# GpSimd rounds the sigmoid in a gate product and makes the floats of a quantised FFN, whose second bias becomes a matrix product

**Profile.** How to read it: one execution, slowest core, us unless ns; L and a number is a source line. 1 busy time by engine, 2 the same in 40 slices (tenths; PEclk the granted TensorE clock), 3 DMA queues, 4 the chain that set the end, 5 groups by cost and what they waited for, 6 DMA issues and landing times. The chain is left out here.

```text
span 1684.5 us, 26733 instructions; the slowest of 8 cores (1675.9 to 1684.5 us)
## 1 busy us (share of the span) xinstructions
PE 1419.1 (84%) x9602; PEld 936.0 (56%) x9602; DVE 1266.9 (75%) x2305; ACT 930.0 (55%) x1491; POOL 471.7 (28%) x548
## 2 busy tenths in 40 slices
PE   7888897999999799959977569996986799766698
PEld 5677675455443244448865357874434587534455
DVE  4888887799799979957768548887897865584643
ACT  4566674777478768886824534442863343266231
POOL 4766762000000000013340137776373001004100
PEclk8899999999999899979989889998997898999799
DMA  6442221333355456678858576662700000000000
GB/s 190 132 132 64 64 76 38 151 151 125 125 163 177 163 186 200 175 256 278 301 183 263 172 185 190 192 190 72 237 1 26 14 14 2 0 1 25 1 1 26
DMA packets 107011, 208.15 MB, mean 124 GB/s; under 512 B 14208, under 2 KB 51968, under 8 KB 105856
## 3 DMA queue, kind: packets, MB, share of 16 engines
q1 hardware_dynamic: 106880, 206.45, 38.5%
HBM read 132.94 MB, written 73.40 MB: 122 GB/s over the span
## 5 line engine op out<-in xcount | busy, mean ns | idle before, releaser
L1061 PE MATMUL q4b_ps_u<-X,wuT_high 128*128 128x512 f16 x384 | 115.7, 383 | 6.2 <-PEq L72 2.5
L1061 PE MATMUL q4c_ps_u<-X,wuT_high 128*128 128x512 f16 x384 | 114.7, 380 | 0.8 <-PEq L72 0.8
L1061 PE MATMUL q4a_ps_g<-X,wgT_high 128*128 128x512 f16 x384 | 114.6, 380 | 0.0
L1611 PE MATMUL q4d_ps_d<-wdT_high,uq 128*128 128x256 f16 x384 | 66.8, 279 | 16.1 <-DVE uq L1556 16.1
L2062 ACT ACTIVATE mlstm_E<-mlstm_ps_a 128x512 f32<-128x512 f32 x96 | 57.2, 596 | 39.3 <-PE mlstm_ps_a L2000 26.4
L276 PE MATMUL att_ps_o<-uq 128*128 128x256 f16 x384 | 52.8, 292 | 27.9 <-issue 27.9
L2129 DVE TENSOR_TENSOR mlstm_C<-mlstm_ps_qk,mlstm_E 128x512 f32<-128x512 f32 x96 | 65.3, 681 | 12.2 <-PE mlstm_ps_qk L2021 9.5
L1061 PE MATMUL q4b_ps_u<-X,wuT_low 128*128 128x512 f16 x192 | 73.5, 383 | 0.0
L1061 PE MATMUL q4c_ps_u<-X,wuT_low 128*128 128x512 f16 x192 | 73.1, 381 | 0.0
L1061 PE MATMUL q4a_ps_g<-X,wgT_low 128*128 128x512 f16 x192 | 72.8, 379 | 0.0
L1528 POOL TENSOR_TENSOR q4d_vp<-q4d_ctx,q4d_vmean 128x256 f32<-128x256 f32 x64 | 45.1, 726 | 89.5 <-DMA values<-q4d_vp 68.9
(11 more groups left out here) (693 smaller groups left out, 4469.6 us busy)
## 6 DMA issues: line engine op xcount, KB each, us to landing
units<-q4a_gate SPq DMA_DIRECT2D x24, 512.0 KB, 2.7
q4b_gate<-units SPq DMA_DIRECT2D x24, 512.0 KB, 4.1
units<-q4b_gate SPq DMA_DIRECT2D x24, 512.0 KB, 4.9
q4c_prod<-units SPq DMA_DIRECT2D x24, 512.0 KB, 4.2
units<-q4c_prod SPq DMA_DIRECT2D x24, 512.0 KB, 4.9
q4d_o<-units SPq DMA_DIRECT2D x24, 512.0 KB, 7.4
values<-q4d_vp SPq DMA_DIRECT2D x32, 260.0 KB, 4.6
mlstm_va<-values SPq DMA_DIRECT2D x32, 260.0 KB, 3.7
```

What stands on the lines that cost most here:

```text
L1061: mm = nc.tensor.matmul(out[:, b * TB:(b + 1) * TB], weights[:, h * H0 + j * P:h * H0 + (j + 1) * P], xp[:, (part * DH + h) * TB:(part * D ...
L1611: mm = nc.tensor.matmul(ps_d[c % BANKS][:, j * D:(j + 1) * D], part_of(c * HQ4 + h // 2, o)[:, h % 2 * TB + j * P:h % 2 * TB + (j + 1) * P ...
```

**Timings so far.**

| what | before |
|---|---|
| median of 3 runs | 1685.84 us |
| the profiled execution: its time, its span | 1686.18 us, 1684.5 us (slowest core; the others from 1675.9) |
| busy over the span: PE, DVE, ACT, POOL | 1419.1, 1266.9, 930.0, 471.7 us |
| gate product, 456 to 594 us: PE, DVE, ACT, POOL busy | 122.45, 136.52, 108.01, 0.00 of 138.00 us, granted clock 0.95 |
| the next stage (output product), 600 to 726 us: the same | 122.94, 111.58, 103.09, 0.00 of 126.00 us, granted clock 0.99 |
| layer 1 hidden, 1180 to 1260 us: the same | 71.69, 72.66, 60.90, 45.26 of 80.00 us, granted clock 0.97 |
| layer 1 down, 1260 to 1286 us: the same | 17.81, 21.52, 6.90, 9.42 of 26.00 us, granted clock 0.80 |

**Task.**

```python
# layer 0 (16-bit activations; act_qdq scales by max|x| / 32767, rounds, clips)
up = act_qdq(x @ lpbq_dequant(w_up).T)
gate = act_qdq(x @ lpbq_dequant(w_gate).T)
sig = fixed_qdq_u16(jax.nn.sigmoid(gate))   # clip(round(65536 * s), 0, 65535) / 65536
gate = act_qdq(gate * sig)
o = act_qdq(gate * up)
return o @ lpbq_dequant(w_down).T
# layer 1 (8-bit activations; xq is clip(round(x / s), 0, 255) * s with s = max(x) / 255)
def quant_linear(x, w, b):
    xq, s_in = quant_act_uint8(x)
    wq, s_w = quant_weight_int8_perchannel(w)
    bq = quant_bias_int32(b, s_in, s_w)     # round(b / (s_in * s_w)) * (s_in * s_w)
    return jnp.einsum('btd,fd->btf', xq, wq) + bq
h = jax.nn.relu(quant_linear(x, w1, b1))
return quant_linear(h, w2, b2)
```

**Modification.** In the gate product GpSimd makes the sigmoid's integers, in place and in float32, in two passes with two operations each: times 65536 plus 2^23, then the smaller of that and 2^23 + 65535, minus 2^23. VectorE multiplies the int16 gate by these floats; the gate's integers have four buffers instead of two. In layer 1's hidden stage ScalarE writes unsigned bytes, and GpSimd copies them to bfloat16; its clipping at zero of the running maximum has a second operation. In the down stage the bias row is no longer copied, multiplied and added to x by GpSimd: four float32 products of a matrix of ones with the bias' diagonal, 512 columns wide, start the sums in PSUM, and some idle products fill TensorE's waits ahead of them.

```diff
--- before.py
+++ after.py
@@ -1229,15 +1229,15 @@
     with Phase(k, "q4b") as ph:
         xT = [x_space(k, c).bitcast(F16) for c in range(NT)]
         ring = [ph.sb(f"gate{i}", [P, UW]) for i in range(RING)]
-        gq = [ph.sb(f"gq{i}", [P, UW], I16) for i in range(2)]
-        sq = [ph.sb(f"sq{i}", [P, UW], U16) for i in range(2)]
+        GQ = 4
+        gq = [ph.sb(f"gq{i}", [P, UW], I16) for i in range(GQ)]
         ps_u = [ph.ps(f"ps_u{i}", [P, UW]) for i in range(BANKS)]
         part, every, top, top_sig = (ph.sb(n, [P, 1]) for n in ("part", "every", "top", "top_sig"))
         top_gq, top_sq = ph.sb("top_gq", [P, 1], I16), ph.sb("top_sq", [P, 1], U16)
         part_ready, every_ready, step, top_step, top_sig_ready = (
             ph.sem(n) for n in ("part_ready", "every_ready", "scale_step", "top_step", "top_sig_ready"))
-        u_done, u_read, gq_ready, sig_ready, sq_ready, prod_ready = (
-            ph.sem(n) for n in ("up_done", "up_read", "gq_ready", "sig_ready", "sq_ready", "prod_ready"))
+        u_done, u_read, gq_ready, sig_ready, sig_rounded, sq_ready, prod_ready = (
+            ph.sem(n) for n in ("up_done", "up_read", "gq_ready", "sig_ready", "sig_rounded", "sq_ready", "prod_ready"))
         g_loaded, prod_stored = ([ph.sem(f"{n}{i}") for i in range(RING)] for n in ("g_loaded", "prod_stored"))
         STEPS = 5
 
@@ -1276,8 +1276,25 @@
 
             @block.gpsimd
             def _(pool):
+                ROUND = 2.0 ** 23
+
+                def sigmoid_rounded(t):
+
+                    pool.wait_ge(sig_ready, t + 1)
+                    home = unit_home(k, ring, t)
+                    pool.tensor_scalar(home, home, 65536.0, ROUND, ALU.mult, ALU.add).then_inc(sig_rounded, 1)
+
+                def sigmoid_integers(t):
+
+                    pool.wait_ge(sig_rounded, t + 1)
+                    home = unit_home(k, ring, t)
+                    pool.tensor_scalar(home, home, ROUND + 65535.0, ROUND, ALU.min, ALU.subtract).then_inc(sq_ready, 1)
+
                 pool.wait_ge(part_ready, 1)
                 nc.gpsimd.partition_all_reduce(every[:, :], part[:, :], P, bass.bass_isa.ReduceOp.max).then_inc(every_ready, 1)
+                for t in range(LAST):
+                    sigmoid_rounded(t)
+                    sigmoid_integers(t)
 
             @block.scalar
             def _(act):
@@ -1285,12 +1302,12 @@
                     if streamed(t // HQ4):
                         at = stream_index(t)
                         act.wait_ge(g_loaded[at % RING], 16 * (at // RING + 1))
-                    wait(act, prod_ready, t - 1)
-                    nc.scalar.activation(gq[t % 2][:, :], unit_home(k, ring, t), ACT.Identity, scale=k.col("gate_mult")).then_inc(gq_ready, 1)
+                    wait(act, prod_ready, t + 1 - GQ)
+                    nc.scalar.activation(gq[t % GQ][:, :], unit_home(k, ring, t), ACT.Identity, scale=k.col("gate_mult")).then_inc(gq_ready, 1)
 
                 def sigmoid(t):
                     act.wait_ge(gq_ready, t + 1)
-                    nc.scalar.activation(unit_home(k, ring, t), gq[t % 2][:, :], ACT.Sigmoid, scale=k.col("gate_scale")).then_inc(sig_ready, 1)
+                    nc.scalar.activation(unit_home(k, ring, t), gq[t % GQ][:, :], ACT.Sigmoid, scale=k.col("gate_scale")).then_inc(sig_ready, 1)
 
                 act.wait_ge(step, STEPS)
                 integers(0)
@@ -1309,14 +1326,9 @@
                     dve.wait_ge(u_done, t + 1)
                     v.tensor_reduce(cols(k.umax, t, 1), ps_u[t % BANKS][:, :], AX.X, ALU.max, apply_absolute_value=True).then_inc(u_read, 1)
 
-                def sigmoid_integers(t):
-                    dve.wait_ge(sig_ready, t + 1)
-                    wait(dve, prod_ready, t - 1)
-                    v.tensor_scalar(sq[t % 2][:, :], unit_home(k, ring, t), 65536.0, None, ALU.mult).then_inc(sq_ready, 1)
-
                 def product(t):
                     dve.wait_ge(sq_ready, t + 1)
-                    v.tensor_tensor_reduce(unit_home(k, ring, t), gq[t % 2][:, :], sq[t % 2][:, :], -1.0, 0.0, ALU.mult, ALU.max,
+                    v.tensor_tensor_reduce(unit_home(k, ring, t), gq[t % GQ][:, :], unit_home(k, ring, t), -1.0, 0.0, ALU.mult, ALU.max,
                                            accum_out=cols(k.pmax, t, 1)).then_inc(prod_ready, 1)
 
                 v.tensor_reduce(part[:, :], k.gmax[:, 0:LAST], AX.X, ALU.max).then_inc(part_ready, 1)
@@ -1333,7 +1345,6 @@
                 dve.wait_ge(step, STEPS)
                 v.tensor_scalar(top_gq[:, :], top[:, :], k.col("gate_mult"), None, ALU.mult).then_inc(top_step, 1)
                 for t in range(LAST):
-                    sigmoid_integers(t)
                     if t + AHEAD < LAST:
                         up_max(t + AHEAD)
                     product(t)
@@ -2192,7 +2203,7 @@
     PAIRS, SLOTS, HELD = FC // 2, 3, 2
     with Phase(k, "q8a") as ph:
         unit, shift = ph.sb("unit", [P, k.NC]), ph.sb("shift", [P, k.NC])
-        xq, xb = ([ph.sb(f"{n}{i}", [P, CT * D], d) for i in range(2)] for n, d in (("xq", I16), ("xb", BF16)))
+        xq, xb = ([ph.sb(f"{n}{i}", [P, CT * D], d) for i in range(2)] for n, d in (("xq", U8), ("xb", BF16)))
         xqT = [ph.sb(f"xqT{i}", [P, DH * TB], BF16) for i in range(3)]
         held = [ph.sb(f"held{i}", [P, 2 * TB]) for i in range(HELD)]
         most, more = ph.sb("most", [P, 2 * TB]), ph.sb("more", [P, 2 * TB])
@@ -2297,36 +2308,39 @@
 
             @block.gpsimd
             def _(pool):
+                def floats(n):
+
+                    pool.wait_ge(xq_ready, (n + 1) * CT)
+                    wait(pool, turned, n - 1)
+                    pool.tensor_copy(xb[n % 2][:, :], xq[n % 2][:, :]).then_inc(xb_ready, 1)
+
+                for n in range(4):
+                    floats(n)
                 for n in range(1, LAST, 2):
+                    if n + 3 < NT:
+                        floats(n + 3)
                     i = n // 2
                     pool.wait_ge(h_copied, i + 1)
                     if i:
                         wait(pool, most_ready, i - 1)
                         pool.tensor_tensor(more[:, :], held[i % HELD][:, :], most[:, :], ALU.subtract).then_inc(more_ready, 1)
+                    if n + 4 < NT:
+                        floats(n + 4)
                     if i:
                         pool.wait_ge(more_ready, i)
-                        pool.tensor_scalar(more[:, :], more[:, :], 0.0, None, ALU.max).then_inc(more_cut, 1)
+                        pool.tensor_scalar(more[:, :], more[:, :], 3.0e38, 0.0, ALU.min, ALU.max).then_inc(more_cut, 1)
                         pool.wait_ge(more_cut, i)
                         pool.tensor_tensor(most[:, :], most[:, :], more[:, :], ALU.add).then_inc(most_ready, 1)
 
             @block.vector
             def _(dve):
                 v = nc.vector
-
-                def floats(n):
-
-                    dve.wait_ge(xq_ready, (n + 1) * CT)
-                    wait(dve, turned, n - 1)
-                    v.tensor_scalar(xb[n % 2][:, :], xq[n % 2][:, :], 0.0, 255.0, ALU.max, ALU.min).then_inc(xb_ready, 1)
-
                 v.memset(k.hmax[:, :], -3.0e38).then_inc(filled, 1)
                 v.tensor_scalar(unit[:, :], k.rstd[:, 0:k.NC], k.col("x_mult"), None, ALU.mult).then_inc(unit_ready, 1)
                 dve.wait_ge(unit_ready, 1)
                 v.scalar_tensor_tensor(out=shift[:, :], in0=k.mean[:, 0:k.NC], scalar=-1.0, in1=unit[:, :], op0=ALU.mult,
                                        op1=ALU.mult).then_inc(unit_ready, 1)
                 dve.wait_ge(filled, 1)
-                floats(0)
-                floats(1)
                 for n in range(NT):
                     for p in range(PAIRS):
                         if pooled(n, p):
@@ -2338,10 +2352,6 @@
                         else:
                             dve.wait_ge(h_done, n * PAIRS + p + 1)
                         v.tensor_reduce(best[:, 2 * p:2 * p + 2, n], src, AX.X, ALU.max).then_inc(h_reduced, 1)
-                        if n == 0 and p == 0:
-                            floats(2)
-                    if n + 3 < NT:
-                        floats(n + 3)
                     if n == NT - 1:
                         dve.wait_ge(most_ready, LAST // 2 - 1)
                         v.tensor_reduce(best[:, FC - 2:FC, 1], by_unit(most[:, :]), AX.X, ALU.max).then_inc(filled, 1)
...
+        ps_scale, ps_idle = ph.ps("ps_scale", [P, 512]), ph.ps("ps_idle", [P, 512])
...
@@ -2390,21 +2400,26 @@
                 pe.wait_ge(part_ready, 1)
                 nc.tensor.matmul(ps_row[0:1, 0:P], part[:, :], k.ident[:, :], start=True, stop=True).then_inc(turned, 1)
                 pe.wait_ge(ones_ready, 1)
+                keep_busy(k, ps_idle[:, :], 1)
                 pe.wait_ge(top_ready, 1)
                 nc.tensor.matmul(ps_every[:, 0:1], ones[0:1, :], top[:, :], start=True, stop=True).then_inc(spread_, 1)
-                for j in range(2):
```

(38 more changed lines are left out.)

**After the run.** The kernel now needs 8.1% more time.

The changed kernel took 1824.22 us (median of 4 runs), the kernel before 1686.13 us beside it: a ratio of 1.0808, 95% interval 1.0789 to 1.0826. It is 138 us slower, where 1697 us were forecast. Some executions of any of these kernels run with a lower granted clock on one or both dies and take longer (the changed kernel's 1938.79 us is one); the ratios leave them out, and since the profiled execution of the kernel with two small GpSimd instructions was such a one, only the order of events and the delays in its trace are used.

The account below looks back on a forecast made before the run. VectorE was taken to set layer 0's gate product's pace, 2.88 us a unit; after the change, the product plus two GpSimd passes would. 1686 + 20 (gate product) - 9 (layer 1) = 1697 us, 1672 to 1735 us 8 times in 10.

Parts of the forecast that it names:

- the price of a pass: Layer 0's gate product: each two-operation GpSimd pass takes about 1.05 us, so product plus two passes make 3.3 us, +20 us.
- a pass of 1.5 us and one of 2.76: Gate product, slower GpSimd passes: at 1.5 us a unit needs 4.2 us, kernel some 1740 us; at 2.76 far beyond.
- the prediction's own sum: Gate product unit: product 1.2 us plus two GpSimd passes of 1.05 us, 3.3 us, over 48 units.
- the product and the passes get in each other's way: Gate product: VectorE's product with two SBUF operands cannot run beside GpSimd's passes; unit 3.3 us, 0.4 more than now.
- TensorE would take over: Gate product, if the product waits not or only in part: TensorE sets 2.63 us a unit, -12 us, kernel 1665 us.
- Layer 1: Layer 1's hidden and down stages: conversions leave VectorE and the bias moves to TensorE, -9 us together.
- The hidden stage: Layer 1's hidden stage: 16 conversions leave nearly filled VectorE, TensorE follows closely, -6 us.
- the down stage: Layer 1's down stage: four GpSimd additions that stretched VectorE's conversions leave, four float32 products join TensorE, -3 us.
- the wrong row: Gate product: GpSimd's two-operation passes priced near its one-input select of 1.10 us, not its one-operation tensor_scalar of 2.76 us.

Follow-up runs that it names:

- run 1696: Quickest single run, 1695.82 us, of the changed kernel with GpSimd's second gate-product pass as multiply by 1.0, add -2^23; that kernel took 1716.28 us.

**Why the prediction was wrong.**

**The main cause.** The kernel is 138 us slower because GpSimd's second pass over the sigmoid, a minimum followed by a subtraction on a 128 x 1024 float32 tile, takes 3.62 us by itself, and 4.47 us beside VectorE's product. With that pass as a multiplication and an addition it took 1.04 us alone and 1.89 us beside the product, the unit fell from 5.57 to 2.98 us, and the kernel to 1716 us (quickest run 1696). The stage has 48 units, of one 128 x 1024 tile each. The four combinations, us per unit (kernel before: 2.85 from product to product):

| | product reads two SBUF tiles | product reads one |
|---|---|---|
| second pass minimum-subtract | 5.57 (changed kernel) | 4.71 |
| second pass multiply-add | 2.98 | 2.60 |

Down the first column stand 2.59 us per unit, 124 us over 48 units: the pair of operations. Along the first row stand 0.86 us, which the product costs when it reads two SBUF tiles and writes one; the kernels with one operand don't write it.

**The step that failed** is the price of a pass. The forecast of 1697 us took a unit as the product, 1.2 us, plus two GpSimd passes. The prediction had a measured one-operation pass of 2.76 us before it, and a select over one input of 1.10 us, that one on bfloat16, and took both two-operation passes to be near the latter, 1.05 us each. That held for the first pass (multiply, add: 1.04 us) and not for the second. The two passes were one term of the sum, at 2.1 us, and measured 4.66 without any waiting. The prediction named a pass of 1.5 us and one of 2.76 as dangers, and even so the range ended at 1735 us: the only tensor_scalar of GpSimd measured on such a float32 tile was the slow one, and it got too little weight. With 3.62 us in place of the second 1.05 the prediction's own sum gives about 1821 us. That it then comes so near 1824 is in part luck: its unit would be 0.3 us too long, 14 us over the stage, while 13 us at the stage's two ends are missing and layer 1 is given about 4 us too much.

**That the product and the passes get in each other's way** was right in kind: with one operand the product takes 1.22 us and the pass 3.62, with two they take 2.05 and 4.47. Its size was too large. The forecast charged a unit with the whole product plus two passes, 3.3 us at quick passes; 2.98 us were measured, since only about 0.85 us of the product is left over beyond the first pass. The Trainium skill, page "SBUF — State Buffer", section "Who interferes with whom", says that a VectorE instruction with two SBUF inputs contends with a GpSimd instruction that reads SBUF, and that the shared ports are an exclusive lock. The trace nearly agrees: in the changed kernel a product that started at 543.83 us, beside a pass that ended at 544.81, ended at 545.88, 1.07 us after it, where the last product, with no pass beside it, took 1.23 us. That it is the two reads, and not the write, is not shown here.

**That TensorE would take over** at about 2.63 us if the product did not wait, saving 12 us, was right: with quick passes and a product of one operand a unit took 2.60 us, and the kernel 1676.67 us. That kernel doesn't form the product, so the gain wasn't on offer to this change, whose product has both its operands in SBUF.

**Missed altogether**: 10 us at the stage's end and 3 at its beginning. At the end: GpSimd runs an ordinary pass after its maximum across partitions, and the next such maximum then starts 10.9 us after its input instead of 0.1 (6.9 to 12.2 on the eight cores). In the kernel before, with nothing but a memset and a multiply-add over a 128 x 1 tile added, it started 9.4 us after it. VectorE, and with it the whole next stage, waits for that maximum. The kernel before has a row of this kind, at a maximum that it runs ahead of time, whose result no engine waits for:

```profile
L1106 POOLq MODIFY_POOL_CONFIG  x2: 11/11/11, 292.8 to 292.9; - x2
L1106 POOL PARTITION_ALL_REDUCE q4a_warmed<-q4a_warm x1: 377/377/377, 299.3 to 299.3; - x1
```

It started 6.4 us after the configuration. At the beginning, the first product waits for the first unit's two passes in a row, 4.8 us (455.49 to 460.32), where the conversion and a maximum ahead of it took 1.7 us.

**Layer 1** was right in direction and by the traces about half in size: 9 us were forecast for its conversions on GpSimd and its bias on TensorE, and 5 are left on core 0 of the changed kernel. With that part alone the kernel took 0.9964 of the time before, and the interval, 0.9940 to 0.9989, still admits 9. The hidden stage gave 4.5 of the 6 us forecast; the down stage 0.5 of 3 (0.7 by the medians of the eight cores). In the down stage the conversions on VectorE had taken 1.0 to 1.5 us beside GpSimd's additions and fell back to 0.42, and the time seems to have gone to four wide float32 products ahead of the sums (timeline of the changed kernel):

```profile
1406.34 4.60 PE L2409 MATMUL q8b_ps_d<-q8b_diag,q8b_ones 128*128 128x512 f32 x8
1406.43 0.42 DVE L2444 TENSOR_SCALAR q8b_hb<-q8b_hq 128x1024 bf16<-128x1024 int16 x1
...
1410.78 1.04 PE L2418 MATMUL q8b_ps_d<-w2T,q8b_hb 128*128 128x256 bf16 x8
...
1412.08 6.28 PE L2418 MATMUL q8b_ps_d<-w2T,q8b_hb 128*128 128x256 bf16 x56
```

VectorE had the first hidden tile ready at 1406.85 us, and TensorE began with it at 1410.78. That the four products are what takes back the gain is read from this trace and was not tried by itself.

**In short**: the unit's time was built from the wrong row. A rate that a trace shows for one operation of an engine was carried over to a pair that no row had.

**What to carry to other kernels.**

Before work moves to GpSimd, measure the very instruction, both operations and the shape: two passes of the same type over the same tile differed by a factor of 3.5. Count the passes at their time beside whatever reads two SBUF tiles on VectorE, not at their time alone. And look at what GpSimd ran before: an ordinary pass between two maxima across partitions cost this kernel 10 us where a scale waits for the second. A maximum run ahead of time, as the kernel before has one at another place, could hide part of it: here GpSimd had finished at 721.9 us and the input came at 727.7, so that by estimate up to 6 us could be saved. That was not tried.

**What was not expected of the hardware.**

- On float32 tiles of 128 x 1024 GpSimd's tensor_scalar took 1.04 us for multiply-add and for minimum-maximum, 2.76 us for a single maximum, and 3.62 us for minimum-subtract (alone). Minimum-add took the same 4.47 us beside the product as minimum-subtract. With a second operation that does nothing the single maximum was 2.7 times as fast. The Trainium skill, page "GPSIMD Engine Reference", section "Engine selection", calls one-input work on GpSimd roughly line-rate; that is so for the first two (1024 elements per partition in 1.04 us) and not for the others, where the measurement decides. What inside GpSimd makes the difference stays open.
- The return from ordinary instructions to a maximum across partitions took 10.9 us in the changed kernel and 9.4 with the two small instructions, 6.9 to 12.2 over the cores of both, with two configuration instructions ahead of it in the queue. The way from a maximum to a multiply-add took 11.9 us; a memset followed the maximum at once. The same page, section "Instruction dispatch", gives about 6 us for the first call of newly loaded code. The kernel before has 6.4 us at one place, and at these it was more; that what the delay is spent on is such loading is not shown.
- Where TensorE waited longer its granted clock was lower: 0.95 over the gate product before, where it was busy for 122 of 138 us, 0.85 in the changed kernel, where it was busy for 145 of 264 us, and 0.98 where it set the pace. The changed kernel's row by windows (window, us, then busy and count of TensorE, its weight loads, VectorE, ScalarE and GpSimd, granted clock, DMA share, GB/s):

```profile
456.00:720.00 264.00, 144.59 (x526) 53.88 (x525) 147.73 (x139) 106.83 (x95) 260.03 (x96) 0.85 0.23 83
```
